# One adaLN transformer layer on one core: the order of TensorE's work at a new group of heads, and of some small steps ahead of block 0

### Which function is being tuned?

```python
mod = (silu(c) @ wmod).reshape(2, 6, 1, -1)
sa, ca, ga, sb, cb, gb = (mod[:, n] for n in range(6))
ga = (2 * (ga >= 0) - 1) * maximum(abs(ga), 0.25)        # gb likewise
h = layernorm(x) * (1 + ca) + sa                         # x: (2, 1024, 256), float32
x = x + ga * attention(h, wq, wk, wv, wo)                # 16 heads of 16, 8 key/value heads
h = layernorm(x) * (1 + cb) + sb
gate, up = split(h @ ternary(w_gate_up).T, 2)            # 1024 hidden columns each
hn = rms_norm(silu(gate) * up)
x = x + gb * (hn @ ternary(w_proj).T)
```

### What was edited?

It has five parts.

1. In units 10, 18 and 26 of blocks 1 to 3 (`AT_NEW_QUAD`), TensorE's order becomes: pair 0 of the scores, `gate_up`, pair 1, `project`, and only then `weigh`.
2. Both halves of the sum of weight part 1 move from block 0 (`scales(1)`) to the prologue, into the fourth turn of its loop, beside those of part 0. The order there becomes: first halves of both parts, split of Q's first group, second half of part 0, split of Q's second group, second half of part 1, flag.
3. `norms_of_k(i)` stands between the second and the third of V's four tiles for i = 1 to 3, no longer behind V.
4. `spread_gate` and the copy of its result move from the prologue into block 0: behind unit 6 on TensorE, behind `scales(2)` on VectorE (`AT_GATE_COPY = 12`). Where it stood, three 128-column products (`REST_FLAG`) follow the turn of `wide`, and the wait for `wo_copied` comes behind both.
5. `AT_QUANTISE` and `AT_SCALES` shift: the sign mask and the multiplication with the scale of part 1 now stand ahead of the first `take_quad` of block 0.

```diff
+        AT_GATE, AT_GATE_COPY = 6, 12
-        AT_QUANTISE = ((0, 1, 2, 3, 4), (6, 8, 10, 11, 12), (14, 15, 16, 18, 19))
-        AT_SCALES = (None, 5, 13)
+        AT_QUANTISE = ((0, 1, 2, 3, 4), (6, 7, 8, 10, 11), (13, 14, 15, 18, 19))
+        FIRST_GROUPS, LAST_GROUPS = slice(0, 1024 // GROUP), slice(1024 // GROUP, 2048 // GROUP)
+        AT_SCALES = (None, 5, 12)
+        AT_NEW_QUAD = (10, 18, 26)
-        REST_WEIGHTS, REST_LN2, REST_H2 = 14, 28, 10
+        REST_WEIGHTS, REST_FLAG, REST_LN2, REST_H2 = 14, 3, 28, 10
...
                     if i == 0:
                         modulation_rest(2 * KC + t)
-                if i:
-                    norms_of_k(i)
+                    elif t == 1:
+                        norms_of_k(i)
...
-            pe.wait_ge(wo_copied, B)
             pe.wait_ge(wide_made, 1)
             turn_in(qn_ps[0:1, 0:HEADS], wide[:], ident[0:HEADS, 0:HEADS]).then_inc(flag_turned, 1)
+            pe.wait_ge(v_copied, BLOCKS)
+            for _ in range(REST_FLAG):
+                mm(v_ps[:, 0:P], ident[:], ident[:], start=True, stop=True)
+            pe.wait_ge(wo_copied, B)
...
-            spread_gate()
...
                 for u in range(UNITS):
+                    scores(i, u, 0, wide)
+                    if ffn and u in AT_NEW_QUAD:
+                        s = AT_FFN.index(u)
+                        gate_up(i, s)
+                        scores(i, u, 1, wide)
+                        if s:
+                            project(i, s - 1)
+                        weigh(i, u - LAG)
+                        continue
                     together = ffn and u in AT_TOGETHER
-                    scores(i, u, 0, wide)
                     if together:
                         scores(i, u, 1, wide)
...
+                    elif u == AT_GATE:
+                        spread_gate()
                     elif u == AT_TOP:
...
                 if i == BLOCKS - 1:
-                    dve.wait_ge(stage_free, 1)
-                    sum_magnitudes(0, slice(0, 1024 // GROUP))
+                    dve.wait_ge(stage_free, 2)
+                    for r in range(2):
+                        sum_magnitudes(r, FIRST_GROUPS)
...
                     split_low(i, grp)
+                    if i == BLOCKS - 1 and grp < 2:
+                        sum_magnitudes(grp, LAST_GROUPS)
                     if i == BLOCKS - 1 and grp == 1:
-                        sum_magnitudes(0, slice(1024 // GROUP, 2048 // GROUP))
                         make_flag()
...
-            dve.wait_ge(misc_made, FIRST_GATE + 1)
-            v.tensor_copy(ffn_gate[:].rearrange("p b n -> p (b n)"), misc_ps[:]).then_inc(misc_free, 1)
...
-                if r:
-                    dve.wait_ge(stage_free, 2)
                     sum_magnitudes(r, slice(0, 2048 // GROUP))
...
+                    if u == AT_GATE_COPY:
+                        dve.wait_ge(misc_made, FIRST_GATE + 1)
+                        v.tensor_copy(ffn_gate[:].rearrange("p b n -> p (b n)"), misc_ps[:]).then_inc(misc_free, 1)
```

More of the change, by code:

```diff
@@ L1028, in turn @@
                         gate_up(i, s)
-                        if s:
-                            project(i, s - 1)
+                        project(i, s - 1)
                     if ffn:
@@ L1169, in _ @@
             with pe.Else():
-                pe.wait_ge(misc_free, FIRST_GATE + 1)
                 wide_operands()
```

### What does the profiler show before the change?

One profiled execution on the slowest core, in us unless ns is written; L12 is line 12 of the kernel. 1 busy time (PEld: TensorE's weight loads), 2 busy tenths in 40 slices (PEclk: granted clock), 3 DMA queues, 4 the chain that ended last, 5 costly groups with the idle time before them and its releaser, 6 DMA issues.

```text
span 428.7 us, 7409 instructions
## 1 busy us (share of the span) xinstructions
PE 390.3 (91%) x2764; PEld 171.2 (40%) x2764; DVE 292.9 (68%) x719; ACT 305.2 (71%) x378; POOL 98.6 (23%) x136
## 2 busy tenths in 40 slices
PE   7999979959999899999998999999989999999883
PEld 6565621113223243444332434443324343448443
DVE  4977689995356567567765675677656756787775
ACT  2446479969997887877978778779787787731441
POOL 3044000000000044252200442422004424320690
PEclk9899989989999999999999999999999999999998
DMA  8934963000000202020300000002000000010001
GB/s 254 353 117 149 257 153 112 0 20 0 21 20 0 57 0 57 2 56 2 104 2 19 2 20 0 20 2 67 2 0 2 2 1 2 2 49 2 1 2 52
DMA packets 17799, 21.23 MB, mean 50 GB/s; under 512 B 2016, under 2 KB 15072, under 8 KB 17760
## 3 DMA queue, kind: packets, MB, share of 16 engines
q1 hardware_dynamic: 16480, 18.62, 14.6%
q0 software_dynamic: 480, 1.57, 1.1%
q10 hardware_dynamic: 800, 0.53, 0.4%
HBM read 13.90 MB, written 6.82 MB: 48 GB/s over the span
## 4 chain that ended last, share of the span: by engine, by line
PE 57%; DVE 26%; ACT 10%; issue 4%; POOL 1%; DMA 1%; DVEq 0%; POOLq 0%; ACTq 0%
PE pv L913 17%; PE ffn L953 9%; PE scores L900 8%; ACT probs L711 8%; PE scores L823 4%; PE ffn L967 4%; DVE pv_squares L1463 2%; PE ffn L843 2%; DVE w_neg L1226 2%; DVE w_pos L1507 2%; PE pv L823 2%; PE scores L1089 2%; DVE w_neg L1504 2%; DVE w_pos L1402 2%; DVE w_pos L1405 2%
## 5 line engine op out<-in xcount | busy, mean ns | idle before, releaser
L711 ACT ACTIVATE probs<-scores 128x1024 f32<-128x1024 f32 x235 | 230.5, 1040 | 43.9 <-PE scores L900 43.5
L913 PE MATMUL pv<-probs,v_all 128*32 128x512 f32 x1024 | 138.7, 614 | 14.6 <-DVE pv_squares L1463 14.0
L900 PE MATMUL scores<-q_wide_op,k_wide_op 48*128 48x512 f16 x470 | 82.3, 387 | 6.4 <-ACT probs L711 4.6
L900 PEld LDWEIGHTS scores<-q_wide_op,k_wide_op 48*128 48x128 f16 x470 | 19.8, 93 | 94.1 <-ACT probs L711 61.7
L1504 DVE SCALAR_TENSOR_TENSOR w_neg<-w_pos,ffn 128x256 f32<-128x256 f32 x48 | 20.2, 421 | 54.0 <-ACT w_pos L715 53.8
L953 PE MATMUL ffn<-w_stage,w_gu_t 128*128 128x256 f16 x384 | 50.2, 274 | 1.1 <-DVE w_pos L1507 1.1
L953 PEld LDWEIGHTS ffn<-w_stage,w_gu_t 128*128 128x128 bf16 x384 | 33.7, 97 | 37.6 <-issue 34.3
L615 POOL TENSOR_TENSOR w_neg<-w_pos 128x256 f32<-128x256 f32 x42 | 27.4, 652 | 91.6 <-DVE w_pos L1507 91.6
L612 POOL TENSOR_TENSOR w_neg<-w_pos 128x256 f32<-128x256 f32 x6 | 4.0, 667 | 167.9 <-DVE w_pos L1507 114.0
L913 PEld LDWEIGHTS pv<-probs,v_all 128*32 128x32 f32 x1024 | 20.6, 108 | 54.5 <-issue 38.4
L1226 DVE TENSOR_TENSOR w_neg<-w_pos,w_neg 128x256 f16<-128x256 f32 x48 | 34.4, 717 | 1.6
(11 more groups left out here) (216 smaller groups left out, 448.2 us busy)
## 6 DMA issues: line engine op xcount, KB each, us to landing
q_wide_op<-q_scratch SPq DMA_DIRECT2D x32, 96.0 KB, 2.4
k_wide_op<-k_scratch SPq DMA_DIRECT2D x16, 192.0 KB, 3.7
x_sb<-_attn_hidden_states_dram SPq DMA_DIRECT2D x4, 512.0 KB, 8.5
w_stage<-in_L_ffn_w_gate_up_dram SPq DMA_DIRECT2D x2, 1024.0 KB, 13.5
q_scratch<-probs SPq DMA_DIRECT2D x8, 256.0 KB, 2.6
out_dram<-w_stage POOLq DMA_DIRECT2D x6, 256.0 KB, 2.6
w_bf<-in_L_wmod_dram SPq DMA_DIRECT2D x1, 1024.0 KB, 9.2
q_scratch<-probs SPq DMA_DIRECT2D x8, 128.0 KB, 3.0
```

The source lines that it names most:

```text
L711: nc.scalar.activation(probs[:, u % RING, p], scores_bank(i, u, p)[:], ACT.Exp).then_inc(probs_made, 1)
L900: ins = mm(scores_bank(i, u, p)[:, e, :], k_op[rows, 2 * g + p, kt * P:(kt + 1) * P], q_op[rows, i % 2, 2 * g + p, :], start=True, stop=True)
L913: ins = mm(pv_ps[32 * h:32 * h + 32, :], v_all[:, i // 2, g, kt, h // 2, :], probs[:, u % RING, h // 2, h % 2, :], start=(kt == 0), stop=( ...
```

### What were the times without the change?

| | |
|---|---|
| three runs | 431.2, 433.25, 433.98 us |
| profiled execution | 430.54 us, of which the span of instructions is 428.7 us |
| PE busy | 390.3 us, 91% of the span |
| ACT busy | 305.2 us, 71% |
| DVE busy | 292.9 us, 68% |
| POOL busy | 98.6 us, 23% |
| chain that ended last, by engine | PE 57%, DVE 26%, ACT 10%, issue 4% |
| mean granted clock of TensorE | 0.984 of full speed |

### What was predicted before the run?

Bound: idle time of TensorE, chiefly 14.0 us waiting for VectorE's transpose of `pv`. Terms 8.0 + 0.8 + 2.5 + 0.9 = 12.2 us, off a median of 433.25, gave 421.0 us; range 416.5 to 426.5 us.

### Faster or slower?

The kernel now needs 2.7% less time.

Four runs of the changed kernel took 419.31 to 420.99 us, median 420.06; four of the kernel before 431.14 to 433.98, median 432.23. The ratio is 0.9726, interval 0.9689 to 0.9763: 12.2 us faster. The profiled execution took 420.99 us, span 419.2 us, mean clock 0.979; TensorE is busy for 93% of the span instead of 91%.

What follows compares the result with a forecast made beforehand.

Steps and rivals of the forecast that it cites:

- New quads: Units 10, 18 and 26 of blocks 1 to 3: reordering fills TensorE's waits for the transpose, gaining 8.0 us.
- The first rival: Units 10, 18, 26: the chain through tanh becomes the bound, costing 4 us of 8, time 425.0 us; chance 0.15.
- pair 1 needs the exponential of unit 17, tight and fits: Units 18 and 26: pair 1's needed exponential ends at about 169.8 us, just before gate_up ends at 169.95.
- Start of block 0: End of the prologue: wide comes earlier, so first scores come at 55.9 instead of 56.74 us, gaining 0.8 us.
- Second transpose: Block 0: VectorE reaches the transpose 3.3 us earlier; TensorE's wait shrinks from 4.28 to 1.8 us, gaining 2.5 us.
- Low clock: Block 0, late weigh to first turned weights: less work at the low clock gains 0.9 us, between 0 and 1.4.
- the second rival: Block 0: clock falls at the shorter wait too and low stretch starts earlier; gain 10.4, time 422.8 us; chance 0.2.
- The gate in block 0: Behind unit 6 of block 0: the gate's products, 1.13 us, are covered by ScalarE's pace; cost 0, uncovered 1.1 us.

Runs made afterwards that it cites:

- the order alone: The kernel before with nothing changed but the new order of TensorE's work in units 10, 18 and 26: 424.66 us, ratio 0.9826 (0.977 to 0.9882).

### Why was the prediction right, and where it wasn't?

The forecast was 421.0 us and the median is 420.06; the gain of 12.2 us between the medians equals the sum of the prediction. The terms did not all come out, though, and part of the agreement is cancellation and luck: for the profiled execution the same sum gives 418.3 us, and it took 420.99; the second group of runs of the changed kernel, six beside eleven of the kernel before, gives 431.24 - 420.56 = 10.7 us.

- **New quads, 8.0 us forecast: 8.33 measured, 8.35 with the order alone.** Units 18 and 26 gave 0.97 us as read in unit 18 (0.95 forecast), unit 10 gave 0.93 (0.75: TensorE stood idle for 0.27 us there where my count left 1.11 - 0.75 = 0.36, and part of the 0.16 us ahead of the next `gate_up` went as well). In each block 0.09 us are lost again by unit 29. The first rival, the tanh's chain as the bound, did not happen: the waits of `gate_up` came to 1.7 us in all. The step "pair 1 needs the exponential of unit 17, tight and fits" was the one that carries the design: where `gate_up` doesn't cover that time, 0.87 us are lost each time.
- **Start of block 0, 0.8 us forecast: 0.54 measured.** This step missed. The flag came 0.88 us earlier (54.71 instead of 55.59), much as forecast, but now ScalarE's copies of wo were later than the flag. I had seen them move back, and took the 0.43 us of issue time ahead of the first scores for the whole cost of the branch. It was only what the gate's products left uncovered. The branch starts when the later of flag and copies of wo is there, and first scores come 1.04 to 1.15 us behind that: before, from 55.45 + 0.14 (end of the flag) to 56.74; after, from 54.04 + 1.12 = 55.16 (end of the copies) to 56.20. VectorE shows the same: 1.55 us of issue time instead of 0.86, and its list began at 56.85, not 56.3.
- **Second transpose, 2.5 us forecast: the wait fell by 2.23** (4.28 to 2.05). VectorE's list was 32.97 us long where I had counted 33.24; its length gave back half of what its start had lost.
- **Low clock, 0.9 us forecast: nothing.** This step failed, and the second rival's mechanism took its place: 2.05 us of waiting were enough for the clock to fall, `weigh` took 1.88 us. Block 0 gained 2.46 us instead of 3.4. About 0.3 us of these may be luck: they are ScalarE's idle time behind the low stretch near 60 us in the execution of before, and the new order alone, with the same prologue, has no such stretch. Filling the wait brought the clock back, 1.57 us up to the turned weights. The other half of that rival, a longer low stretch at the start of block 0, did not come; the three products held it off.
- **The gate in block 0, 0 forecast: 0.** Its products stand at 67.67 us, where ScalarE has no idle time. The first transpose of block 0 is now waited for, 0.92 us, likewise under cover of ScalarE.
- **The tail, not in the sum: -1.83 us in the profiled execution.** The terms above add to 11.33 us; why the medians differ by 12.2 is not shown, as the runs without a profile have only their time and mean clock.

At the second transpose the clock fell in all ten profiles in which TensorE waited there for 1.7 to 4.5 us, and in none of the four in which that time was filled or gone; at the start of block 0 it fell in both profiles without the three products and in none of the ten with them. The rule that I weighed against the change agrees with both (the Trainium skill, "TensorE: Matmul & The Clock Gate", section "What's actually happening": the throttled clock is the default, and activity releases it).

Where a low stretch lies differs from profile to profile: the one of the prologue began between 10 and 14 us, and block 0 of the kernel before had one near 60 us, of which the kernel with the new order alone, whose prologue is the same, has none. The same section of the Trainium skill says that the gate watches activity without regard to when the kernel starts, with which this agrees.

### What carries over to other kernels?

Where an engine waits for a result that takes a fixed time, put work there that needs neither that result nor the engine that is late next, and keep the late engine's feed right behind it; moving either alone only renames the wait. Cut two traces at the same instructions and compare stage by stage, since medians of whole runs hide a miss of 1 us in one stage behind the clock of another. An issue time beside other work is a lower bound: the work above it may cover most of it.

### What did the runs show of the hardware that I had not expected?

- TensorE was busy for 0.51 of the 2.00 us from 88 to 90, and by 91 us the granted clock was 0.50 for 3 us, in the midst of a kernel that keeps TensorE busy for 93% of the time.
- A branch on a flag in memory delayed TensorE's next product by 1.04 to 1.15 us behind the last thing that it waits for, in all fourteen profiles: 1.15 in the two in which the flag comes last, 1.04 to 1.11 in the twelve in which ScalarE's copies do.
- At half clock, a last sum of eight one-column products took 1.71 us instead of 0.95, and the low stretch of the tail cost 1.2 to 1.9 us in seven of twelve profiles.
